# The four engines' lists of a head-by-head attention kernel in another order

### What is the reference?

```
x = x + 0.5 * ffn(layernorm(x));  x = x + attn(layernorm(x));  x = x + 0.5 * ffn(layernorm(x))
q, k, v = silu(causal conv of 4 taps (x @ Wq.T, Wk.T, Wv.T))      # 16 heads of 128
v_hat = k @ Wsv.T; three statistics of v_hat against v go through two small MLPs: beta, amp
g = -exp(A_log) * softplus(amp * k / |k| + dt_bias)
S = S * exp(g_t); S = S + k_t (v_t - k_t S) beta_t; o_t = (q_t / sqrt(128)) S   # scan over tokens
o = rmsnorm(o) * sigmoid(x @ Wg1.T @ Wg2.T + bg2); attn = o @ Wo.T
```

### What does the change do?

The lists of PE, ACT, DVE and POOL have the same steps in another order, and the table `WIDE` follows PE's new list. No step's content changes. Some steps that stood at the end of an iteration for slot `j` now stand in the next one for `j - 1`, or the other way round; that alone moves nothing, as an engine knows no border between iterations. SP's list is the same. PE, DVE and POOL have the same instructions in the same numbers. ACT has 263 table loads in the program where it had 262.

```diff
--- before
+++ after
@@ -341,9 +341,9 @@
         clear(nc, tabs["x_loaded"])
 
 
-WIDE = (("qc", "project", 0), ("gate", "finish", 1), ("vT", "project", 1), ("bc_a", "mix", 1), ("v", "project", 0),
-        ("vhat", "project", 1), ("bc_c", "mix", 1), ("kT", "inverse", 1), ("k", "project", 0), ("q", "project", 0),
-        ("oT", "finish", 1))
+WIDE = (("qc", "project", 0), ("vT", "project", 1), ("bc_a", "mix", 1), ("v", "project", 0), ("vhat", "project", 1),
+        ("bc_c", "mix", 1), ("kT", "inverse", 1), ("q", "project", 0), ("oT", "finish", 1), ("gate", "finish", 0),
+        ("k", "project", 0))
 XQ, XK, XV = range(3)
...
 
             for j in range(slots + 1):
+                place_turned(j - 1)
                 start_inverse(j)
-                place_inverse(j - 1)
-                place_turned(j - 1)
+                longer_decays(j - 1, 0)
+                decayed_q(j - 1)
+                place_query_scores(j - 1)
+                longer_decays(j - 1, 1)
                 query_key(j - 1)
-                longer_decays(j - 1, 0)
-                longer_decays(j - 1, 1)
                 longer_decays(j - 1, 2)
                 longer_decays(j - 1, 3)
-                place_query_scores(j - 1)
                 longer_decays(j - 1, 4)
                 longer_decays(j - 1, 5)
+                place_inverse(j)
                 longer_decays(j - 1, 6)
-                decayed_q(j - 1)
 
...
@@ -1108,24 +1108,23 @@
             for j in range(slots + 1):
+                project_q_carry(j)
                 solve(j - 1, 0)
                 out_products(j - 1, 0)
                 level_x(j - 1, 1)
                 out_products(j - 1, 1)
-                project(j - 1, XK, (3,))
+                project(j - 1, XK, (2,))
+                write_state(j - 1, 0)
+                out_products(j - 1, 2)
                 correct(j - 1, 1)
-                out_products(j - 1, 2)
-                project_q_carry(j)
-                write_state(j - 1, 0)
                 out_products(j - 1, 3)
                 products(j - 1, 0)
-                gate_rows(j - 1)
+                project(j - 1, XK, (3,))
                 turn_features(j - 1)
+                level_x(j - 1, 2)
+                out_products(j - 1, 4)
                 read_state(j - 1, 1)
-                out_products(j - 1, 4)
-                level_x(j - 1, 2)
                 out_products(j - 1, 5)
-                turn_v(j - 1)
                 correct(j - 1, 2)
                 out_products(j - 1, 6)
                 products(j - 1, 1)
@@ -1134,58 +1133,59 @@
                 out_products(j - 1, 7)
                 level_x(j - 1, 3)
                 out_products(j - 1, 8)
-                second_layer(j - 1)
                 write_state(j - 1, 1)
                 out_products(j - 1, 9)
-                products(j - 1, 2)
+                turn_v(j - 1)
+                second_layer(j - 1)
                 correct(j - 1, 3)
                 out_products(j - 1, 10)
+                products(j - 1, 2)
                 read_state(j - 1, 2)
                 out_products(j - 1, 11)
                 spread(j - 1, "bc_a", 1, amp, bc_a)
                 project(j, XV, (0,))
+                solve(j - 1, 2)
+                out_products(j - 1, 12)
                 level_x(j - 1, 4)
-                out_products(j - 1, 12)
-                solve(j - 1, 2)
                 out_products(j - 1, 13)
+                products(j - 1, 3)
+                write_state(j - 1, 2)
+                out_products(j - 1, 14)
                 correct(j - 1, 4)
-                out_products(j - 1, 14)
-                products(j - 1, 3)
+                out_products(j - 1, 15)
                 predict(j - 1)
-                project(j, XV, (1,))
-                write_state(j - 1, 2)
-                out_products(j - 1, 15)
                 level_x5(j - 1)
                 out_products(j - 1, 16)
-                products(j - 1, 4)
                 read_state(j - 1, 3)
                 out_products(j - 1, 17)
+                products(j - 1, 4)
+                correct5(j - 1)
+                out_products(j - 1, 18)
+                project(j, XV, (1,))
                 project(j, XV, (2,))
                 solve(j - 1, 3)
-                out_products(j - 1, 18)
-                correct5(j - 1)
                 out_products(j - 1, 19)
+                products(j - 1, 5)
                 project(j, XV, (3,))
                 write_state(j - 1, 3)
                 out_products(j - 1, 20)
-                products(j - 1, 5)
-                token_sums(j - 1)
                 level_x6(j - 1)
                 out_products(j - 1, 21)
+                products(j - 1, 6)
                 spread(j - 1, "bc_c", 0, coef, bc_c)
                 turn_k(j - 1)
-                products(j - 1, 6)
-                read_state(j, 0)
-                project(j, XK, (0,))
                 correct6(j - 1)
                 out_products(j - 1, 22)
                 project(j, XQ, (0,))
                 project(j, XQ, (1,))
+                turn_o(j - 1)
+                read_state(j, 0)
+                token_sums(j - 1)
+                gate_rows(j)
                 project(j, XQ, (2,))
-                turn_o(j - 1)
                 project(j, XQ, (3,))
+                project(j, XK, (0,))
                 project(j, XK, (1,))
-                project(j, XK, (2,))
                 last_products(j - 1)
 
...
@@ -1439,46 +1439,46 @@
             for j in range(slots + 1):
-                take_raw(j - 1, XQ)
-                take_w(j - 1, 0)
-                take_x(j - 1, 1)
-                silu_of(j - 1, XV)
-                take_raw(j - 1, XK)
-                silu_of(j - 1, XQ)
-                take_x(j - 1, 2)
-                take_features(j - 1)
-                take_v(j - 1)
+                take_q_carry(j)
                 hidden_silu(j - 1)
                 take_w(j - 1, 1)
-                gate_tanh(j - 1)
                 take_x(j - 1, 3)
+                take_v(j - 1)
+                silu_of(j - 1, XQ)
+                square_values(j - 1)
+                silu_of(j - 1, XK)
+                square_k(j - 1)
+                take_w(j - 1, 2)
+                take_x(j - 1, 4)
                 square_q(j - 1)
-                square_values(j - 1)
-                take_q_carry(j)
-                silu_of(j - 1, XK)
-                take_x(j - 1, 4)
                 soft_plus(j - 1)
-                take_w(j - 1, 2)
+                take_x5(j - 1)
+                beta_exp(j - 1)
+                take_inverse5(j - 1)
+                square_predictions(j - 1)
+                take_turned5(j - 1)
+                take_w(j - 1, 3)
+                take_level5(j - 1)
                 decays(j - 1)
-                beta_exp(j - 1)
-                take_x5(j - 1)
-                square_predictions(j - 1)
-                square_k(j - 1)
-                take_w(j - 1, 3)
-                take_turned5(j - 1)
-                take_inverse5(j - 1)
                 take_raw(j, XV)
                 normed(j - 1)
+                take_x6(j - 1)
+                o_squares(j - 1)
                 error_magnitudes(j - 1)
-                o_squares(j - 1)
...
@@ -1795,63 +1795,63 @@
             for j in range(slots + 1):
-                new_state(j - 1, 0)
+                invert(j - 1, 1)
+                pick(j - 1, 0)
                 turn_inverse(j - 1, 1)
+                conv_tap(j - 1, XQ, 1)
                 scale_up(j - 1, 0)
-                conv_tap(j - 1, XK, 0)
-                pick(j - 1, 0)
+                conv_tap(j - 1, XQ, 2)
+                gate_norm(j - 1)
                 invert(j - 1, 2)
                 right_side(j - 1, 1)
-                pick(j - 1, 1)
                 turn_inverse(j - 1, 2)
                 scale_up(j - 1, 1)
+                conv_tap(j - 1, XK, 0)
+                new_state(j - 1, 1)
                 conv_tap(j - 1, XK, 1)
-                new_state(j - 1, 1)
                 logits(j - 1)
+                pick(j - 1, 1)
...
                 pick(j - 1, 2)
                 turn_inverse(j - 1, 4)
+                pick(j - 1, 3)
+                new_state(j - 1, 2)
+                errors(j - 1)
                 agreements(j - 1)
-                new_state(j - 1, 2)
-                pick(j - 1, 3)
-                errors(j - 1)
                 right_side(j - 1, 3)
-                pick(j - 1, 4)
                 scale_up(j - 1, 4)
                 coefficients(j - 1)
+                pick(j - 1, 4)
+                scale_up(j - 1, 5)
                 invert(j, 0)
+                pick_queries(j - 1, 5)
                 take_o(j - 1)
-                scale_up(j - 1, 5)
                 new_state(j - 1, 3)
+                turn_inverse(j, 0)
                 scaled_keys(j - 1)
-                turn_inverse(j, 0)
-                pick_queries(j - 1, 5)
+                conv_tap(j, XV, 0)
+                decayed_keys(j - 1)
+                conv_tap(j, XV, 1)
```

(15 more changed lines are left out.)

19 lines of the change are left out of this document (12 added, 7 removed).

### What did one profiled run look like?

How to read it: one execution, slowest core, us unless ns; L and a number is a source line. 1 busy time by engine, 2 the same in 40 slices (tenths; PEclk the granted TensorE clock), 3 DMA queues, 4 the chain that set the end, 5 groups by cost and what they waited for, 6 DMA issues and landing times. The chain is left out here.

```text
span 2129.6 us, 99730 instructions; the slowest of 8 cores (2089.0 to 2129.6 us)
## 1 busy us (share of the span) xinstructions
PE 2002.9 (94%) x40520; PEld 1361.6 (64%) x40520; DVE 1731.3 (81%) x5443; ACT 1485.5 (70%) x4744; POOL 407.6 (19%) x1027
## 2 busy tenths in 40 slices
PE   4978999999999999999999999999999999999996
PEld 2535676666666666666666666666666666667553
DVE  5937889888888888888988888887988889897533
ACT  2347778787877877777877777776877777777312
POOL 1001211222221222112222212221222212121100
PEclk9978999999999998999999898998999899998898
DMA  4000000000000000000000000000000000001000
GB/s 152 1 15 18 3 20 4 19 3 4 19 4 19 3 19 4 19 4 19 4 6 17 4 19 3 19 4 19 4 15 8 4 21 3 23 23 68 4 2 20
DMA packets 17852, 33.84 MB, mean 16 GB/s; under 512 B 2668, under 2 KB 5496, under 8 KB 17144
## 3 DMA queue, kind: packets, MB, share of 16 engines
q1 hardware_dynamic: 17400, 27.48, 4.1%
HBM read 25.11 MB, written 2.36 MB: 13 GB/s over the span
## 5 line engine op out<-in xcount | busy, mean ns | idle before, releaser
L793 PE MATMUL h_ps_wide<-yT,wqkv 128*128 128x512 f32 x1152 | 628.9, 650 | 8.5 <-PEq L86 4.9
L1681 DVE TENSOR_TENSOR h_keys<-h_keys,h_decay_up 128x512 f32<-128x512 f32 x384 | 271.0, 706 | 99.4 <-PE h_ps_high L917 98.0
L700 POOL COPY full<-h_N 32x128 f32<-32x128 f32 x256 | 73.5, 287 | 1178.8 <-DVE h_N L1703 1170.8
L1647 DVE TENSOR_SCALAR h_keys<-h_keys 128x512 f32<-128x512 f32 (+2 forms) x640 | 283.9, 458 | 11.6
L793 PEld LDWEIGHTS h_ps_wide<-yT,wqkv 128*128 128x128 f32 x1152 | 199.8, 205 | 89.9 <-issue 80.4
L1341 ACT COPY xl<-h_ps_bt 128x64 f32<-128x64 f32 x256 | 54.7, 214 | 183.9 <-PE h_ps_bt L930 174.7
L930 PEld LDWEIGHTS h_ps_bt<-h_T,lower 32*32 32x32 f32 x8192 | 93.2, 111 | 108.1 <-issue 72.8
L917 PE MATMUL h_ps_low<-h_keys 128*32 128x16 f32 (+1 forms) x6656 | 143.8, 198 | 11.6 <-issue 9.8
L1244 ACT ACTIVATE h_unread<-h_sq_e 128x128 f32<-128x128 f32 x512 | 151.4, 303 | 0.2
L1503 DVE SCALAR_TENSOR_TENSOR h_v<-raw,conv_tab,h_v 128x512 f32<-128x512 f32 x192 | 143.0, 745 | 9.4 <-ACT h_v L1217 9.2
L943 PEld LDWEIGHTS h_ps_bt<-h_N,xl 32*32 32x32 f32 x8192 | 97.9, 115 | 76.9 <-ACT xl L1341 60.4
(11 more groups left out here) (237 smaller groups left out, 4638.3 us busy)
## 6 DMA issues: line engine op xcount, KB each, us to landing
x<-in_x SPq DMA_DIRECT2D x4, 1024.0 KB, 13.6
wqkv<-in_wq SPq DMA_DIRECT2D x16, 256.0 KB, 2.7
wqkv<-in_wk SPq DMA_DIRECT2D x16, 256.0 KB, 3.2
wqkv<-in_wv SPq DMA_DIRECT2D x16, 256.0 KB, 4.3
yT<-in_wo SPq DMA_DIRECT2D x4, 1024.0 KB, 6.1
ffn_w<-in_ffn_w SPq DMA_DIRECT2D x1, 1024.0 KB, 6.1
bwT_kept<-bwT SPq DMA_DIRECT2D x1, 1024.0 KB, 6.3
h_wg2h<-in_wg SPq DMA_DIRECT2D x16, 64.0 KB, 4.1
```

Of the source, the lines that this page charges most:

```text
L793: mm = pe.matmul(out[:, :], M["wqkv"][:, n % 2, x, t * P:(t + 1) * P], M["yT"][:, t, i * TT:(i + 1) * TT], start=(t == 0), stop=(t == sh.k ...
L1647: dve.tensor_scalar(x, x, GRID, GRID, ALU.add, ALU.subtract).then_inc(Sm[signal], 1)
L1681: dve.tensor_tensor(both, both, by, ALU.mult).then_inc(Sm["scaled"], 1)
```

### How fast was the old version?

| | |
|---|---|
| median of 2 runs | 2124.4 us (2110.5 to 2138.29) |
| the profiled execution | 2132.38 us |
| its span, core 0 (the slowest) | 2129.6 us |
| spans of the eight cores | 2089.0 to 2129.6 us |
| PE busy | 2002.9 us (94%) |
| PEld (weight loads, beside PE) | 1361.6 us (64%) |
| DVE busy | 1731.3 us (81%) |
| ACT busy | 1485.5 us (70%) |
| POOL busy | 407.6 us (19%) |

### What did the forecast say?

PE sets the pace, slowed by clock falls in narrow steps. 68 us gained less 10 lost takes 58 off 2132.4, giving 2074; the runs' median lies 8 lower, so 2066 us, range 2015 to 2130.

### Did it help?

Run time went down by 3.4%.

The changed kernel takes 2058.6 us (median of 11 runs, lowest 2051.2) beside 2133.2 us for the kernel before (10 runs, lowest 2110.5) on the same chips: a ratio of **0.966, with a 95% interval of 0.962 to 0.969**. The ratio leaves out executions in which a whole die ran at a lower clock; they set the highest times (2241.0 and 2287.7 us). The forecast was 2066 us, "faster", with a range of 2015 to 2130.

A forecast was written before the change was run, and what follows sets the result against it.

The forecast's parts named there:

- The price of a low-clock microsecond: Time lost per microsecond of TensorE at its lower clock: 0.43 us, taken between 0.37 (two cores) and about half (two heads).
- The falls removed: In the main stretch, two thirds of the low-clock time goes: 158 of 237 us, at 0.43, gains 68 us.
- the longest narrow run: PE's longest run of narrow steps, said to bring clock falls: from 4.11 us behind V's turn to 3.49 in front.
- the first move (the key slice): Key projection's last slice moves behind the first products: 0.4 + 0.4 + 0.4 us off in three slots of four, sometimes 0.9 more.
- the second (V's turn): V's 0.59 us transpositions move before the second layer, cutting the narrow stretch into runs of 3.49 and 1.54 us.
- Token sums and features: At the slot's end, later token sums leave DVE no slack before PE's features' turn: 0.3 us in half of 64 slots, 10 us lost.
- The idle time before L845: Sign that the features step is right: PE's idle time before the features' turn stays under 20 us.
- Rival 2: PE waits for DVE at the features' turn, ahead of the narrow run, and the clock still falls: 2169 us; chance 0.15.
- Priced at nothing: Moved key slices, query taps, SiLU of K and ACT's decays, with POOL's order and the gate's product, cost no time.
- Start and end: Program outside the main stretch, 440 us with about 104 of 341 low-clock microseconds, taken as untouched.
- The clock does not follow: Rival: falls stay because waits lengthen the front run of 3.49 us; 2105 to 2135 us, chance 0.27.
- All falls gone: Rival: no clock falls remain in the narrow stretch; 2022 us, or 2032 with the wait, chance 0.18.

The follow-up runs named there:

- e2: Changed kernel with V's turn alone put back on PE to its old place in front, behind the second level and state read; ratio 1.002.
- e9: Changed kernel with V's turn alone moved further ahead on PE, behind the second solve and ahead of the third level; 0.961, 2045.6 us.
- e10: Changed kernel with V's turn moved one place ahead on PE, behind the third level and ahead of the second state write; 0.963, 2050.1 us.
- e7: The kernel of e3 with the unread products of e4 added; 1.037, 2222.3 us.
- e8: Changed kernel with the key slices one place later each and the features' turn behind the second state read, no work added; 0.984, 2104.2 us.
- e1: Kernel before with V's turn alone moved on PE to ahead of the second layer, its ACT copy and the second layer placed as in the change; 1.024.
- e3: Changed kernel with the key projection's fourth slice alone put back behind the third, ahead of state write, correction and first products; 1.030.
- e5: Changed kernel with two unread 128-column products ahead of each of the two feature layers in every slot; 0.982, 2101.4 us.
- e4: Kernel before with two unread 128-column products ahead of each of the two feature layers in every slot; 0.988.
- e12: Kernel before with twenty unread narrow products (32 by 32 by 16 columns) ahead of each of the two feature layers in every slot; 1.078.
- e6: Changed kernel with two unread 128-column products ahead of the hidden layer only, in every slot; 0.973, 2079.8 us.

### Why was the prediction right, and what it had wrong?

**The price of a low-clock microsecond**, 0.43, chosen between 0.37 and 0.5: the fit through 96 heads gives 0.42 before and 0.43 after. Right, with some luck: the 0.37 was read from core 2, which stood at 0.81 of the clock for 126 us (last section), a value between the two levels that the forecast counted with.

**The falls removed**, two thirds: 14.8 to 4.9 us a head is 67%. Over 14 heads that is 139 us, times 0.43 = 60 us; by the phases the 14 heads shrank by 57.7 us (mean of the cores). The forecast had 68, since it started from the 237 us of the slowest core, where the mean core has 14.8 x 1690 / 115.7 = 216. Its mechanism, the longest narrow run, is borne out by e2, e9 and e10, while e7 and e8 show that it is not the whole of it; the forecast also said rightly that the front run would stay the weak one. That the share came out at 67% is luck: it was taken by judgement between none and all, and the low clock goes from 14.8 to 4.9 us over runs of 4.11 and 3.54 us, so steeply that the lengths alone did not give it.

**The parts of the edit.** The forecast gave the first move (the key slice) 1.2 to 2.1 us off the stretch and a small share of the effect, and the second (V's turn) the larger one. There is no such split. The first without the second (e2) gives 0.7 us a head of low clock's price (1.6 x 0.43) and loses it in waits; the second without the first (e1, e3) makes the kernel slower; the gain is that of the pair.

**Token sums and features**, 10 us lost: this term was mis-sized. As waits for a feature it is about 0: 5.7 us in all where 8.8 us were before. From the last feature to the features' turn are 0.9 to 1.2 us in three slots of four, where 0.7 us of passing on were read before. In the slot above, the last feature on DVE and PE's wide products beside it:

```profile
1054.67 0.16 DVE L1560 TENSOR_SCALAR h_feat<-h_cos 128x4 f32<-128x4 f32 x1
```

```profile
1054.83 1.13 PE L793 MATMUL h_ps_wide<-yT,wqkv 128*128 128x512 f32 x2
```

The feature is there at 1054.83 and PE still has a slice to do until the turn at 1055.79. The slack is only 0.2 us or a little more, but it is slack, not a deficit. The idle time before L845 on core 5, of PE and of its weight load together, is 14.1 + 5.7 = 19.8 us, just under the 20 that were named; 5.7 us (5 times) are waits for a feature, of which PE's own is 1.9. Rival 2, the new wait, did not come.

**Priced at nothing** (key projection, taps, decays, POOL, gate): heads without a fall take 109.4 us (40 heads seen) where the fit of the kernel before has 109.0 to 109.5, and e5's take 0.4 us more than e4's. So these and the features' step together cost between 0 and 0.4 us a head, 0 to 6 us in all. DVE's busy time per head is 100.3 us on core 5, 1.5 less than forecast.

**Start and end**, taken as untouched: this is the second term that missed. As means over the cores, the time from the first features' turn over the next four slots fell from 102.7 to 93.9 us, the last three slots by 3.3 and the end by 2.6 us: 14.7 us in all. So the profiled executions differ by 72 us (mean of the cores) where 58 were forecast. The two misses, 10 us too much lost and 15 too little gained, point the same way, and the smaller gain in the heads (58 where 68 were forecast) offset them in part. That the sum came out close is thus partly luck.

The first of these phases has a second cause, of which no run shows that the change touches it: on cores 2, 3, 6 and 7 of before the clock stood at a third value. They took 106.4 us for that phase and the others 98.9, so about 4 of its 8.8 us are this, and the first head behind it (121.6 and 112.4 us) has a share too. One stretch of 50 us of core 2 in the filling of the pipeline, before and after:

```profile
200.00:250.00 50.00, 49.67 (x1002) 33.28 (x999) 38.30 (x120) 35.67 (x114) 12.00 (x30) 0.73 0.01 3
```

```profile
200.00:250.00 50.00, 48.00 (x1258) 34.15 (x1254) 45.75 (x154) 43.57 (x137) 13.86 (x30) 1.00 0.02 4
```

The last section has more of it. The ratio measured against the runs beside it (0.966) is 0.7% better than the forecast's 2066 / 2124.4 = 0.973, which lies just outside the interval of 0.962 to 0.969.

**Rivals.** "The clock does not follow" is out: 0.97 in the main stretch. "All falls gone" is close to what e9 reaches, 2045.6 us; its 2022 needs the last 2 us of low clock a head as well (about 12 us in 14 heads) and e9's 0.9 us a head of waits (13 us), and the waits of e8 show what comes against it.

**Still open**: whether e9 beats the changed kernel; why e7 has three times the low clock of after with runs of the same length; which of the two ways in which e12's products are smaller matters; and what, among heads with the same list, lets one fall and the next not.

### What carries over to other kernels?

Read the granted clock over stretches of equal work, and ask which run of narrow operations stands before each fall. Here the falls went mostly with the longest run without a wide product or a group of full-width operations, and not with idle time or the stretch's total length. Such a group that the kernel has anyway (four transpositions served) should stand so that both runs beside it are short. Look at the runs that a move leaves, and move neighbours together: V's turn without the slice made the kernel slower, and the slice without V's turn gave nothing. Where the kernel has no such group to spare, unread ones paid for themselves (0.988), but cost 3 to 4 us a head, while the order cost at most 0.4. And do not shorten runs at the price of work that others wait for (e8).

### What was not expected of the hardware?

The granted clock has a third value. On cores 2, 3, 6 and 7 of the kernel before, the records hold about 0.81 between the two levels for 126 to 129 us, mostly in the filling of the pipeline (it is mixed with 0.5 in the row of 0.73 above), and halves of a product of 512 columns start 527 ns apart where it is 431 ns at full clock and 853 ns at 1.2 GHz. From the first features' turn to the ninth these cores took 227.9 us and the other four 211.3; with 11 us more at 1.2 GHz (5 us by the price above), some 12 us are this value's. It showed there in the profiled executions of before, e5, e6, e7 and e8, on two or four cores and for 115 us or more, for 10 us or less and mostly at the program's end in those of e1 to e4, and not in those of after or e9 to e12; no run shows what brings it.

A narrow operation's time at the low clock is not twice that at the full one: steps of 32-row products start 0.37 us apart at full clock and 0.56 at the low one, while wide halves (431 and 853 ns) and transpositions (109 and 213 ns) double. That would fit a price below 0.5; it was not tried by itself.
